# Message-passing layer on one core: the edge stage's last gathers one chunk later, the last piece of x in three parts

### What is the reference?

```python
# x (100000, 48), 25000 edges sorted by dst; the inner layer swaps the roles: it gathers at dst, adds at src
gate = silu(edge_attr @ W1.T + b1) @ W2.T + b2
gate = gate + sum(emb[z[src]] * (emb[z[dst]] @ adaptW.T), axis=-1)
msg  = gate * x[dst] * (cw * node_vec[dst])[:, None]
agg  = segment_sum(msg, src) / clip(segment_sum(node_vec[dst], src), 1e-8)
h    = layernorm(x + agg) * gamma + beta
out  = layernorm(x + h)
```

### What does the change do?

The constant `TAIL` goes from 4 to 3, so that the 148 spread gathers lie behind 46 chunks (0 to 45) and not 45 (0 to 44). The last 33 columns of x, sent in one transfer behind piece 43, are sent in three parts of 11, behind pieces 41, 42 and 43; the short transfer of the last rows goes behind piece 40.

```diff
-TAIL = 4
+TAIL = 3
...
                 sp.dma_start(xc[:, lo:lo + CJ, :], x_v[:, lo:lo + CJ, :]).then_inc(s_xp[k % RING], 16)
+                if k == FREE_PIECE:
+                    sp.wait_ge(s_xpad, 1)
+                    sp.dma_start(xc[0:REST, NJ, :], x[NJ * P:N, :]).then_inc(s_x, 16)
+                if k > FREE_PIECE:
+                    a, b = (XLOOP + (NJ - XLOOP) * n // 3 for n in (k - FREE_PIECE - 1, k - FREE_PIECE))
+                    sp.dma_start(xc[:, a:b, :], x_v[:, a:b, :]).then_inc(s_x, 16)
             load(NCH - 1)
 
-            sp.wait_ge(s_xpad, 1)
-            sp.dma_start(xc[:, XLOOP:NJ, :], x_v[:, XLOOP:NJ, :]).then_inc(s_x, 16)
-            sp.dma_start(xc[0:REST, NJ, :], x[NJ * P:N, :]).then_inc(s_x, 16)
...
-            dve.wait_ge(s_x, 32)
+            dve.wait_ge(s_x, 64)
```

### What did one profiled run look like?

One profiled execution on the slowest core, in us unless ns is written; L12 is line 12 of the kernel. 1 busy time (PEld: TensorE's weight loads), 2 busy tenths in 40 slices (PEclk: granted clock), 3 DMA queues, 4 the chain that ended last, 5 costly groups with the idle time before them and its releaser, 6 DMA issues.

```text
span 925.6 us, 14089 instructions
## 1 busy us (share of the span) xinstructions
PE 647.3 (70%) x3490; PEld 503.0 (54%) x3490; DVE 654.0 (71%) x2214; ACT 498.5 (54%) x1466; POOL 771.2 (83%) x551
## 2 busy tenths in 40 slices
PE   0658755777777667677756848772488888888885
PEld 0547655777676656566756747771244444444442
DVE  5556766666666666665555636670799999999994
ACT  0627544444444444444433424420388888888887
POOL 7778888888888888888888788765899999999992
PEclk9877777666666776765656555665699999999998
DMA  8995544444444444444434434322434444444432
GB/s 268 416 389 126 93 77 77 83 81 83 83 83 82 82 83 82 82 83 82 83 49 82 81 50 83 32 13 28 130 111 146 146 146 153 156 155 156 146 109 108
DMA packets 76091, 106.41 MB, mean 115 GB/s; under 512 B 36978, under 2 KB 55938, under 8 KB 74242
## 3 DMA queue, kind: packets, MB, share of 16 engines
q1 hardware_dynamic: 40416, 94.75, 30.8%
q0 software_dynamic: 34496, 9.96, 14.9%
q10 hardware_dynamic: 1122, 1.04, 0.4%
HBM read 61.92 MB, written 43.79 MB: 114 GB/s over the span
## 4 chain that ended last, share of the span: by engine, by line
POOL 44%; issue 28%; DVE 12%; DMA 12%; ACT 2%; PE 1%; DVEq 0%; POOLq 0%; SPq 0%; ACTq 0%
POOL sums L439 28%; POOL arena L425 15%; DMA sums<-arena 11%; DVE vsum L782 3%; DVE ss L794 3%; DVE arena L825 1%; DVE arena L829 1%; DVE rs L800 1%; ACT arena L565 1%; DVE rs L821 1%; DVE rt L816 1%; PE ps L950 0%; DVE rm L806 0%; DMA arena<-sums 0%; DVE ss L788 0%
## 5 line engine op out<-in xcount | busy, mean ns | idle before, releaser
L439 POOL DMA_INDIRECT sums<-arena x196 | 311.5, 1589 | 69.8 <-issue 58.6
L425 POOL DMA_INDIRECT arena<-in_table,arena x196 | 196.8, 1004 | 59.6 <-issue 52.3
L894 PE MATMUL ps<-arena 128*128 128x196 bf16 x784 | 129.4, 354 | 98.5 <-ACT arena L501 98.2
L907 PEld LDWEIGHTS ps<-arena 128*128 128x128 f32 x980 | 171.1, 265 | 10.8 <-DVE arena L760 2.6
L894 PEld LDWEIGHTS ps<-arena 128*128 128x128 bf16 x784 | 108.0, 143 | 112.8 <-ACT arena L501 105.2
L907 PE MATMUL ps<-arena 128*128 128x49 f32 x980 | 164.8, 341 | 2.5 <-DVE arena L760 2.5
L501 ACT ACTIVATE arena<-arena 128x512 bf16<-128x512 int32 x196 | 129.7, 712 | 24.1 <-DMA arena<-in_attr 12.3
L565 ACT ACTIVATE arena<-ps,rs 128x48 f32<-128x48 f32 x644 | 140.5, 339 | 0.0
L508 ACT ACTIVATE arena<-ps,arena 128x512 bf16<-128x512 f32 x49 | 33.6, 686 | 154.9 <-PE ps L852 154.9
L470 POOL TENSOR_TENSOR arena<-arena,rt 128x816 f32<-128x816 f32 x46 | 105.6, 2295 | 5.8 <-DVE rt L816 5.8
L950 PE MATMUL ps<-vsum,mean_w 128*128 128x480 f32 (+1 forms) x184 | 74.9, 530 | 37.9 <-DVE vsum L782 37.9
(11 more groups left out here) (108 smaller groups left out, 1094.3 us busy)
## 6 DMA issues: line engine op xcount, KB each, us to landing
sums<-xc SPq DMA_DIRECT2D x14, 1372.0 KB, 23.4
out<-arena SPq DMA_DIRECT2D x45, 408.0 KB, 2.6
xc<-in_x SPq DMA_DIRECT2D x44, 408.0 KB, 4.6
arena<-in_src_row SPq DMA_DIRECT2D x49, 256.0 KB, 3.3
arena<-sums SPq DMA_DIRECT2D x45, 220.5 KB, 2.8
arena<-sums SPq DMA_DIRECT2D x45, 196.0 KB, 2.7
arena<-in_attr SPq DMA_DIRECT2D x49, 80.0 KB, 4.0
arena<-in_table,arena POOLq DMA_INDIRECT x196, 4.2
```

The source lines that it names most:

```text
L425: pool.indirect_dma_start(tg[r][:, t, :], None, table, bass.IndirectOffsetOnAxis(ap=cols[:, g:g + 1], axis=0)).then_inc(s_tg[r], 16)
L439: pool.indirect_dma_start(sums, bass.IndirectOffsetOnAxis(ap=idx[r][:, t:t + 1], axis=0), agg[q][:, t, :], None, compute_op=ALU.add).then_ ...
L894: last = mm(p_look[g][:, b * ZW:(b + 1) * ZW], above[f % 2][:, k, t * P:(t + 1) * P], zdiff[:, k, :], start=(k == 0), stop=(k == ZK - 1))
L907: last = mm(p_agg[:, k * S:(k + 1) * S], mk[:, o:o + P], rhs[:, t, :], start=(t == k), stop=(t == C - 1))
```

### How long did it take before?

| what | value |
|---|---|
| device time, median of 3 runs | 926.18 us (926.0 to 926.69) |
| the profiled execution | 927.74 us, span 925.6 us |
| GpSimd (POOL) busy | 771.2 us, 83% |
| VectorE (DVE) busy | 654.0 us, 71% |
| TensorE (PE) busy | 647.3 us, 70% |
| ScalarE (ACT) busy | 498.5 us, 54% |
| scatter issues, L439 | 196, mean 1589 ns |
| gather issues, L425 | 196, mean 1004 ns |
| last scatter's issue | 642.46 us |

### What was expected?

GpSimd's issue bounds the edge stage, its end hanging on a chain the change exposes: 90.5 us from chunk 41 to 46, less 61.1 before, less 3.8 earlier start, gives 25.6 us more: 951.8 us, range 944 to 957.

### What happened to the run time?

New time over old: 1.0396, so slower.

| | before | after |
|---|---|---|
| device time, median | 926.75 us (926.0 to 929.87, 6 runs) | 964.47 us (960.27 to 967.21, 6 runs) |
| ratio of the two | | 1.0396, 95% interval 1.0367 to 1.0425 |
| the profiled execution | 927.74 us, span 925.6 us | 962.06 us, span 960.2 us |
| GpSimd busy | 771.2 us, 83% | 775.9 us, 81% |
| first scatter of chunk 41 | 556.05 us | 554.58 us |

A forecast was written before the change was run, and what follows sets the result against it.

The forecast's parts named there:

- the direction: Whole kernel: slower by over 0.2%, chance 0.91; within 0.2%, 0.03; faster by over 0.2%, 0.06.
- gathers moved later fill idle time: Edge stage, GpSimd: moved gathers fill idle time, as chunk 46 waited 4.16 us for a landing; alone, about 923.5 us.
- 0.65 us lost ahead of chunk 43: Chunk 43: the 0.65 us lost behind the big piece of x, beyond the usual 0.30, may go.
- a chunk's sums wait for the gathers two chunks on: End of edge stage: chunk c's sums wait for chunk c + 2's gathers, which TensorE and ScalarE take first.
- Which scatters would wait, and for which gather: Chunks 42 to 46: the gathers that count are number 1, 1, 2, 3 and 4 of their groups.
- the price of the exposed chain: Chunks 42 to 46: 9.0 us each from the gather that counts, 2.99 to the cast plus 5.87 to evacuation's end.
- The sum: Chunk 41's start to chunk 46: 5 x 7.6 scatters, 6 x 1.25 gathers, 5 x 9.0 chain: 90.5 us, before 61.1.
- the one chunk that was read: Chunk 46 in the kernel before: cast at 607.56, evacuation ended at 613.43, 5.87 us, taken for all five steps.
- chunk 41 starts about 3.8 us earlier: Chunk 41's start: about 3.8 us earlier, with three gathers fewer ahead of it.
- the last two chunks keep their length: Last two chunks of the edge stage, behind chunk 46's start: they keep their lengths.
- The node stage: Node stage, after the edge stage: it keeps its length.
- five steps: From chunk 41 to chunk 46, each step with 7.6 us of scatters and 9.0 us of chain, plus gathers.

### Why the direction was right and the size too small

**The main cause.** The change put the last gathers one chunk closer to the scatters that depend on them. A chunk's sums wait for the gathered rows of the chunk two further on, though they don't use them, because VectorE casts those first, TensorE spreads them first, and ScalarE builds their one-hot before it evacuates the sums. In the kernel before, a whole group of scatters (about 7.5 us) stood between the last gather and the scatters that depend on it, and with the wait for the landing behind that group it covered the chain: chunk 46's sums were evacuated at 613.43 us, and its scatters, held by the landing of the scatter before, started at 617.18. With the change no scatters stand between, only the gathers behind the one that counts, and GpSimd stood idle five times, 35.9 us in all, ahead of the scatters of chunks 42 to 46. From chunk 41's first scatter to chunk 46's it took 95.57 us for 61.13, so 34.4 us more; the profiled spans differ by 34.6. With the constant `TAIL` alone changed the kernel took 966.2 us against 928.35 us; with the parts of x alone 928.08 us; with one single gather moved one chunk later 935.78 us. With the whole change, but with TensorE and ScalarE finishing a chunk's sums before they take up the next gathered chunk, it took 939.76 us, 24.7 us under the 964.47 us of the change; that order in the kernel before took 927.43 us against 928.58 us. The trace names VectorE's index instruction as what ended the waits, but that one belongs to the next chunk; the evacuation of the sums, 0.86 us ahead of each scatter, is what they waited for.

**Which of the two orders, TensorE's or ScalarE's.** The run moved both. In the kernel after TensorE's was the later one: ScalarE had been free for 0.78 us when TensorE's group ended ahead of chunk 46. So TensorE's order alone could have won at most that much of this wait before ScalarE's own order held it; no run moved one alone.

**The prediction that gathers moved later fill idle time: true in itself, and never reached.** It saw the 4.16 us that GpSimd had waited ahead of chunk 46 and said that gathers moved there would fill them. The chain took more. It also said that 0.65 us lost ahead of chunk 43, behind the one big transfer of x, might go. With the parts of x alone GpSimd stood idle 0.30 us there for 0.95, as forecast, but the kernel's time did not change (928.08 us for 928.35).

**The prediction that a chunk's sums wait for the gathers two chunks on: right.** It was read from the code's order and from the trace of the kernel before, and the single moved gather shows it.

**Which scatters would wait, and for which gather: right.** The forecast was that chunks 42 to 46 wait for the first, first, second, third and fourth gather of the group just ahead of them. The waits were 4.78, 6.06, 7.39, 8.47 and 9.20 us, for groups of 4, 3, 3, 3 and 4 gathers, so that 3, 2, 1, 0 and 0 gathers were left to fill them.

**The step that failed: the price of the exposed chain, taken as 9.0 us in each of five chunks, with 7.6 us for each chunk's scatters.** The sum gave 90.5 us from chunk 41's first scatter to chunk 46's; it took 95.57 us (554.58 to 650.15). From the start of the gather that counts to the scatters it took 9.58, 9.61, 9.62, 9.41 and 10.15 us, 48.4 us and not 45. One piece was too large: from that gather to VectorE's cast it was 2.3 to 2.5 us in four chunks and 3.03 in the last, where the sum had 2.99 in all five (12.8 us together, not 15). Two pieces were too small. From VectorE's cast to the evacuation's end it took 6.25 or 6.26 us each time, not 5.87 (31.3 us, not 29.4). And from the evacuation's end to the first scatter there are 0.86 us each time, for which the sum had 0.1 (4.3 us, not 0.7).

The 5.87 us came from the one chunk that was read. The same trace has 6.25 and 6.26 us for the four chunks ahead of it, and the 0.4 us between lie in TensorE's first matmuls, which ran at the higher of its two clock levels in that one chunk. These are the cast, TensorE's spread and ScalarE's evacuation one chunk earlier in the kernel before, then the spread in the chunk that was read, and last the spread in the kernel after:

```profile
594.41 0.17 DVE L682 CAST arena<-arena 128x4 bf16<-128x4 int32 x1 [5.17 <-DMA arena<-in_table,arena]
...
594.64 0.61 PE L852 MATMUL ps<-arena 128*128 128x128 bf16 x4 [3.05 <-DVE arena L682]
...
600.33 0.34 ACT L537 ACTIVATE arena<-ps 128x196 f32<-128x196 f32 x1 [0.79 <-PE ps L907]
...
607.78 0.40 PE L852 MATMUL ps<-arena 128*128 128x128 bf16 x4 [2.80 <-DVE arena L682]
...
643.26 0.61 PE L855 MATMUL ps<-arena 128*128 128x128 bf16 x4 [12.17 <-DVE arena L685]
```

In the chunk that was read TensorE's granted clock was 1.00 (2.4 GHz) from 605.0 to 608.2 us, most of which it stood idle (605.0 to 607.8), and the spread took 0.40 us. In the kernel after it was 0.50 (1.2 GHz) from 636.0 to 652.0 us, through an idle stretch of 12.17 us too, and the spread took 0.61 us; from the cast to the start of the group it was 1.54 us for 1.15. The group itself took 4.34 us in both. So the low clock is part of the chain's price, but it is not the cause of the loss: in the kernel before the chain ran at 0.50 or 0.51 in the four chunks ahead, and no scatter waited for it.

The 0.86 us stood in the trace of before as well and was overlooked. This is its chain of waits, in order of time (start, us, what), at a scatter that had waited for the landing of the one before:

```profile
623.18 3.24 DMA sums<-arena
...
626.55 0.74 issue
627.29 1.55 POOL sums L439
```

623.18 + 3.24 is 626.42: 0.87 us from the release to the start, where an instruction that did not have to wait follows after 0.30. The Trainium skill, Perfetto Trace Analysis, section Optimization Strategy, says to find the gaps on the engine and to identify the semaphore that each waits on and the instruction that updates it. Followed from that update to the scatter's start, this gap holds the 0.87 us.

The other 1.7 us of the 5.1 lie in the scatters and gathers: the first scatter behind each wait took 2.09 us instead of 1.61.

**The prediction that chunk 41 starts about 3.8 us earlier: it started 1.47 us earlier** in the profiled execution. The gathers up to there were indeed three fewer, but the very first scatter came 0.6 us later (68.90 us for 68.31) and the scatters up to there took 1.6 us longer (261.3 us busy for 259.7). In the kernel with the constant alone changed chunk 41 started at 557.33 us, later than before. In the four kernels whose gathers were not moved up to that chunk it started between 556.05 and 558.49 us, so 2 us can't be forecast from one trace.

**The prediction that the last two chunks keep their length: 1.9 us longer** (from chunk 46's first scatter to chunk 48's 21.6 us, 650.15 to 671.74, for 19.7 before, 617.18 to 636.90). One scatter took 3.19 us, and the first of chunk 46 2.09. The node stage kept its length: 288.5 us from chunk 48's first scatter to the end of the span, 288.7 before.

**The account.** Predicted were 25.6 us more, 951.8 us in all; the spans differ by 34.6. The difference is 5.1 (five steps) + 2.3 (start of chunk 41) + 1.9 (last two chunks) - 0.3 (rest), 9.0 us. The medians differ by 37.7, and those last 3 us lie between executions: the profiled one took 962.06 us, the second shortest of six. No trace here shows where they went. The range ended at 957, too low for a sum of which five terms were one and the same estimate taken from one chunk: an error of 1 us in it counts five times.

### What carries over to other kernels?

When work is moved later on an engine that runs at its limit, ask of each thing it makes not only who needs it but who stands behind that consumer in its engine's program order; here the sums of chunk c waited for data of chunk c + 2 that they don't use. Here one chunk less between a gather and the scatters that hang on it turned no wait into waits of 4.8 to 9.2 us, and one gather of 196 in the wrong place cost 7.4 us. A chain that is laid open is read in more than one chunk before it is counted five times, and it is priced from the release of the wait to the start of the next instruction, not from end to end of the busy times, and a releaser that the profile names is checked against the count that the wait asks for.

### What did the runs show of the hardware?

- By the profile, GpSimd started a scatter 0.86 us after the event that it had waited for, for an evacuation by ScalarE and for a landing (0.87 us) alike; without a wait the gap was 0.30 us.
- TensorE's granted clock was 1.00 (2.4 GHz) from 605.0 to 608.2 us of the kernel before, of which it stood idle up to 607.78, and 0.50 (1.2 GHz) from 636.0 to 652.0 us of the kernel after, of which it stood idle up to 643.26. The same four matmuls took 0.40 us and 0.61 us. A group of 20 float32 matmuls took 4.34 us in a stretch at 0.50 and 2.75 us in a stretch at 0.85 (653.43 to 656.20 us of the kernel after).
- Scatters and gathers that GpSimd starts in the course of VectorE's long `scalar_tensor_tensor` over x took longer, by about what was left of that instruction. From the timeline after:

```profile
649.75 1.00 DVE L760 SCALAR_TENSOR_TENSOR xc<-arena,xc 128x816 f32<-128x816 f32 x1
...
650.15 2.09 POOL L442 DMA_INDIRECT sums<-arena  x1 [9.20 <-DVE arena L752]
...
660.41 1.86 DVE L775 SCALAR_TENSOR_TENSOR xc<-arena,xc 128x1632 f32<-128x1632 f32 x1
660.50 3.19 POOL L442 DMA_INDIRECT sums<-arena  x1 [2.46 <-DMA sums<-arena]
```

  The first began with 0.60 us of VectorE's instruction left and took 2.09 us, 0.5 over the usual 1.55 to 1.61. The second began with 1.77 us left and took 3.19, 1.6 over. The next scatter's start moved with it, 3.49 us after the second's where 1.9 is usual. In the kernel with one gather moved it was 3.14 us with 1.72 left, and with the parts of x alone 2.39 us with 0.97 left. A gather that began with 0.61 us left (551.55 us of the kernel after) took 1.47 us for the usual 0.98. It was otherwise where the two began together: with the constant alone changed, a scatter that began 0.01 us after the start of such an instruction kept its 1.54 us.

```profile
663.28 1.90 DVE L772 SCALAR_TENSOR_TENSOR xc<-arena,xc 128x1632 f32<-128x1632 f32 x1
663.29 1.54 POOL L439 DMA_INDIRECT sums<-arena  x1 [2.38 <-DMA sums<-arena]
```

  So did a scatter that was already under way (511.03 us of the kernel after, with VectorE's instruction starting at 511.30). The exposed chain ended each time just under this instruction, so all five first scatters paid. The Trainium skill, SBUF — State Buffer, section Who interferes with whom, tells of a port pair that VectorE and GpSimd share as an exclusive lock: a VectorE instruction with two inputs in SBUF contends with a GpSimd instruction that reads SBUF, and the order of issue decides who blocks. These rows agree with that. No run took VectorE's instruction away to show it, and none shows which access of an indirect DMA it is that waits.
